# Attention and expert kernel: folds and small loads in other places, heads added in the projection, fp32 gate and output transposes, compares on VectorE

## The diff under test

- GpSimd folds the batch norm before all low parts instead of between the second and the fourth; TensorE, ScalarE and VectorE make its inputs before the first shift (bank 3 instead of 7).
- qw and kw are loaded by SP, the small vectors by ScalarE's queue, the group-norm vectors in one tile with the biases; vb and b2 are loaded to many partitions.
- VectorE no longer adds the high and low halves of the heads (`hw` to `on`); TensorE transposes both, against `pw` with doubled rows. The input goes into the same bank by a separate matmul ahead (`residual`, `residual_T`).
- `constants` is split: ScalarE adds the bias (`input_rows`), VectorE copies and fills at the start.
- The gate's input is transposed and multiplied in fp32 instead of as two fp16 parts.
- GpSimd's two compares for `comb` go to VectorE; its last part of `w1` comes after the dispatch compares, and the first half of the first expert layer waits for two parts instead of four.
- At the end yt is transposed instead of multiplied by the identity into a bank that holds t1; VectorE adds t1T and writes both halves of `osb`.
- The numbers of keep-warm matmuls change at several places.

```diff
-W = (8, 6, 0, 0, 4, 3, 2, 1, 3, 4, 2)      # keep-warm matmuls: opening (0, 1, 4), second attention (5 to 10)
+W = (8, 5, 0, 0, 4, 2, 2, 1, 0, 3, 2)
...
 @block.sync
 def _(sp):
     sp.dma_start(xview[0:C], chan).then_inc(s["d_x"], 16)
-    for k, v in enumerate((gn_w, gn_b)):
-        sp.dma_start(vecg[k:k + 1, :].rearrange("o (r c) -> o r c", r=2), row(v).unsqueeze(1).to_broadcast([1, 2, C])).then_inc(s["d_vecg"], 16)
+    for k, w in enumerate((qw, kw)):
+        sp.dma_start(wqk_n[k * C:(k + 1) * C, :].rearrange("o (r c) -> o r c", r=2), twice(w, [C, 2, C])).then_inc(s["d_wqk"], 16)
     sp.dma_start(xview[C:P], chan).then_inc(s["d_x2"], 16)
-    vq = vecs[:, :].rearrange("p (h r d) -> p h r d", h=2, r=REP)
-    for k, v in enumerate((qb, kb)):
-        src = v.rearrange("(p h d) -> p h d", p=HP, h=2).unsqueeze(2).to_broadcast([HP, 2, REP, DH])
-        sp.dma_start(vq[k * HP:(k + 1) * HP], src).then_inc(s["d_vec"], 16)
     sp.dma_start(wvp_n[0:C, :].rearrange("o (r c) -> o r c", r=2), twice(vw, [C, 2, C])).then_inc(s["d_wvp"], 16)
...
-    sp.dma_start(wvp_n[C:P, 0:C], pw).then_inc(s["d_wp"], 16)
+    for r in range(2):
+        sp.dma_start(wvp_n[C:P, :].rearrange("o (h r d) -> o h r d", h=HEADS, r=2)[:, :, r, :],
+                     pw.rearrange("o (h d) -> o h d", h=HEADS)).then_inc(s["d_wp"], 16)
...
+    layer1_fold()
+    layer1_scaled()
     for i in range(NI - 1):
         e_low_half(i)
-        if i == 1:
-            layer1_fold()
-        if i == 2:
-            layer1_scaled()
     weights_low(0)
...
-    gate_parts()
...
     rsqrt(1, 0)
     rsqrt(1, 1)
-    pool.wait_ge(s["x2_lo"], 1)
+    pool.wait_ge(s["disp_ok"], 2 * NCH)
     weights_low(3)
-    token_of(6)
-    token_of(7)
...
+    keep_warm(1, 3)
...
+    def residual(b):
+        pe.wait_ge(s["pj_in"], 3)
+        pe.wait_ge(s[("s_max", "e_ok")[b]], (NI - 1, NI)[b])
+        for c in range(CPB):
+            mm(bank[TB[b]][:, c * C:(c + 1) * C], xp[C:P, b, c * P:(c + 1) * P], ident2[C:P, 0, :], start=(c == 0), stop=False,
+               skip_group_check=True)
+    def residual_T(b):
+        pe.wait_ge(s["pj_in"], 3)
+        if b == 0:
+            pe.wait_ge(s["bn_Bs"], 1)
+            pe.wait_ge(s["w1_ok"], 1)
+        else:
+            pe.wait_ge(s["s_max"], NI)
+        mm(bank[XB[b]][:, 0:NTOK], ident2[C:P, :, :].rearrange("p r c -> p (r c)"), xp[C:P, b, :], start=True, stop=False,
+           skip_group_check=True)
     def out_proj(b):
-        pe.wait_ge(s["pj_in"], 3)
-        pe.wait_ge(s[("s_max", "e_ok")[b]], NI)
         pe.wait_ge(s["ot_ok"], b + 1)
         for c in range(CPB):
-            last = mm(bank[TB[b]][:, c * C:(c + 1) * C], otx[:, b, c * P:(c + 1) * P], pwi[:, 0, :], start=True, stop=True)
+            last = mm(bank[TB[b]][:, c * C:(c + 1) * C], ot[:, b, c * P:(c + 1) * P], pwt[:, 0, :], start=False, stop=True,
+                      skip_group_check=True)
         last.then_inc(s["t0_ok"], 1)
     def out_proj_T(b):
-        pe.wait_ge(s["bn_Bs"], 1)
-        pe.wait_ge(s["w1_ok"], 1)
         pe.wait_ge(s["ot_ok"], b + 1)
-        mm(bank[XB[b]][:, 0:NTOK], pwi[:, :, :].rearrange("p r c -> p (r c)"), otx[:, b, :], start=True,
-           stop=True).then_inc(s["t0T_ok"], 1)
+        mm(bank[XB[b]][:, 0:NTOK], pwt[:, :, :].rearrange("p r c -> p (r c)"), ot[:, b, :], start=False, stop=True,
+           skip_group_check=True).then_inc(s["t0T_ok"], 1)
...
     def t1_T(b):
-        pe.wait_ge(s[("t1_lo", "t1_lo2")[b]], 1)
-        for c in range(CPB):
-            last = nc.tensor.transpose(bank[AB[b]][:, 0:P].bitcast(F16)[:, c * P:(c + 1) * P], t1s[:, b * CPB + c, :], ident16[:, :])
+        pe.wait_ge(s["t1_ok"], b + 1)
+        for c in range(CPB):
+            last = nc.tensor.transpose(bank[AB[b]][0:C, c * P:(c + 1) * P], t1[:, b * CPB + c, :], ident[:, :])
         last.then_inc(s["t1_T"], 1)
     def gate(b):
-        pe.wait_ge(s["g16_ok"], 2)
         pe.wait_ge(s["t1T_ok"], b + 1)
         for c in range(CPB):
-            for k in range(2):
-                last = mm(bank[AB[b]][:, NTOK + c * NE:NTOK + (c + 1) * NE], t1T[:, b * NTOK + c * P:b * NTOK + (c + 1) * P],
-                          g16[:, k, :], start=(k == 0), stop=(k == 1))
+            last = mm(bank[AB[b]][:, NTOK + c * NE:NTOK + (c + 1) * NE], t1T[:, b * NTOK + c * P:b * NTOK + (c + 1) * P],
+                      gwc[0:C, :], start=True, stop=True)
...
     def first_layer(gr):
-        pe.wait_ge(s["w1e_ok"], 4)
+        pe.wait_ge(s["w1e_ok"], (2, 4)[gr])
...
     def combine(gr):
-        pe.wait_ge(s["comb_ok"], (EG, NE - 2)[gr])
-        if gr == 1:
-            pe.wait_ge(s["comb_ok2"], 2)
+        pe.wait_ge(s["comb_ok"], (EG, NE)[gr])
...
     scores(1)
-    keep_warm(2, 3)
+    layer1_weights()
+    keep_warm(2, 4)
...
+    pe.wait_ge(s["gwc_ok"], 1)
     scores_T(1)
...
             shift(step)
...
-            layer1_weights()
             project_low()
-        if step == 7:
-            keep_warm(1, 0)
-        if step == 6:
+        if step == 5:
             layer1_weights_2()
         if step >= 3:
...
-    keep_warm(2, 1)
+    residual(0)
+    residual_T(0)
     weighted(NI - 3)
-    keep_warm(1, 1)
+    keep_warm(1, 3)
     heads_T(0)
     weighted(NI - 2)
-    keep_warm(1, 1)
+    residual(1)
     out_proj(0)
     weighted(NI - 1)
     out_proj_T(0)
-    keep_warm(2, 1)
+    residual_T(1)
     heads_T(1)
     keep_warm(1, 3)
     out_proj(1)
...
-    keep_warm(5, 3)
+    keep_warm(2, 3)
     t1_T(0)
     keep_warm(2, 3)
...
-    keep_warm(2, 3)
+    keep_warm(3, 3)
     counts()
...
     combine(1)
     for b in range(B):
-        pe.wait_ge(s[("h_ok", "h_ok2")[b]], (1, EG)[b])
-        for c in range(CPB):
-            mm(bank[HB[0][b]][0:C, c * P:(c + 1) * P], t1[:, b * CPB + c, :], ident[:, :], start=(c == 0), stop=False,
-               skip_group_check=True)
-    for b in range(B):
         pe.wait_ge(s["ynum_ok"], b + 1)
         for c in range(CPB):
-            last = mm(bank[HB[0][b]][0:C, c * P:(c + 1) * P], yt[:, b * CPB + c, :], ident[:, :], start=False, stop=True,
-                      skip_group_check=True)
+            last = nc.tensor.transpose(bank[HB[0][b]][0:C, c * P:(c + 1) * P], yt[:, b * CPB + c, :], ident[:, :])
         last.then_inc(s["o_T"], 1)
...
-        a.dma_start(wqk_n[k * C:(k + 1) * C, :].rearrange("o (r c) -> o r c", r=2), twice(w, [C, 2, C])).then_inc(s["d_wqk"], 16)
-    a.dma_start(vbrow[0:1, :].rearrange("o (r c) -> o r c", r=NCH),
-                row(vb).unsqueeze(1).to_broadcast([1, NCH, C])).then_inc(s["d_vb"], 16)
+    for k, v in enumerate((gn_w, gn_b)):
+        a.dma_start(vecs[4 + k:5 + k, :].rearrange("o (r c) -> o r c", r=2), row(v).unsqueeze(1).to_broadcast([1, 2, C])).then_inc(s["d_vec"], 16)
+    vq = vecs[:, :].rearrange("p (h r d) -> p h r d", h=2, r=REP)
+    for k, v in enumerate((qb, kb)):
+        src = v.rearrange("(p h d) -> p h d", p=HP, h=2).unsqueeze(2).to_broadcast([HP, 2, REP, DH])
+        a.dma_start(vq[k * HP:(k + 1) * HP], src).then_inc(s["d_vec"], 16)
+    a.dma_start(vbb[:, :], row(vb).to_broadcast([P, C])).then_inc(s["d_vb"], 16)
...
+    def input_rows():
+        act.wait_ge(s["cols2_ok"], 1)
+        a.activation(xp[C:P, :, :], xd[C:P, :].rearrange("p (b n) -> p b n", b=B), ACT.Identity,
+                     bias=cols2[C:P, 0:1]).then_inc(s["pj_in"], 1)
...
     values_high()
+    layer1_weights()
     for step in range(NI + 1):
+        if step == NI - 1:
+            e_high(step - 1)
         if step < NI:
             exps(step)
         if step == 0:
             qk_high(1, 0)
-        if step >= 1:
+        if step >= 1 and step != NI - 1:
             e_high(step - 1)
         if step == 1:
             qk_high(1, 1)
         if step == 2:
-            layer1_weights()
             qk_last()
-        if step == 6:
+        if step == 4:
+            input_rows()
+        if step == 5:
             layer1_weights_2()
     heads_out(0)
...
     expert_weights(2)
+    expert_weights(3)
...
-    t1_high(0)
-    t1_high(1)
     t1_out(0)
     t1_out(1)
     x2_out()
     gate_exps()
-    expert_weights(3)
     slot_copies()
     dispatched(0)
...
     not_finite(1)
-    act.wait_ge(s["o_T"], B)
-    act.wait_ge(s["osb_ok"], 1)
-    a.activation(osb[:, 1, :], bank[HB[0][1]][0:C, 0:NTOK], ACT.Copy).then_inc(s["osb_ok"], 1)
...
         v.reciprocal(rinv[:, b, :].unsqueeze(2), heads[:, :, 2 * DH:VW]).then_inc(s["rinv_ok"], 1)
         dve.wait_ge(s["rinv_ok"], b + 1)
-        v.tensor_tensor(hw[:, b, :, :], heads[:, :, 0:2 * DH], rinv[:, b, :].unsqueeze(2).to_broadcast([P, CPB * HEADS, 2 * DH]),
-                        ALU.mult).then_inc(s["hw_ok"], 1)
-        dve.wait_ge(s["hw_ok"], b + 1)
-        v.tensor_reduce(on[:, b, :, :], hw[:, b, :, :].rearrange("p g (k d) -> p g d k", k=2), AX,
-                        ALU.add).then_inc(s["on_ok"], 1)
```

(128 more changed lines are left out.)

13 lines of the change are left out of this document (removed).

## The program it belongs to

```python
# stage 0
xn = group_norm(x, 8 groups) * gn_w + gn_b
q, k, v = conv1x1(xn, qw, qb), conv1x1(xn, kw, kb), conv1x1(xn, vw, vb)     # 4 heads of 16
attn = softmax(q.k / 4)
x = conv1x1(attn @ v, pw, pb) + x
t = tokens(x)                                                               # 2 x 256 x 64
# stage 1
h = layernorm(t); energy = (h Wq^T)(h Wk^T)^T; a = softmax(energy)
a = a / (1e-6 + a.sum(axis=1))
bn = gamma * ((h - a^T h) Wt^T + bt - bn_mean) * rsqrt(bn_var + 1e-5) + beta
t = t + h + relu(bn)
# stage 2
h = layernorm(t); logits = h @ gate_w + gate_b
idx, prb = argmax(softmax(logits)), its probability                          # one expert a token
pos = the token's number within its expert; kept = pos < 80
y = (relu(buf[expert] @ w1 + b1) @ w2 + b2)[idx, pos] * prb * kept
out = t + nan_to_num(y)                                                      # back to channels
```

## Baseline

| what | before |
|---|---|
| median of 3 runs | 66.23 us (66.15 to 66.47) |
| the profiled execution, its time | 66.13 us |
| its span in the profile | 64.3 us |
| TensorE matmul busy | 55.3 us, 86% |
| VectorE busy | 44.9 us, 70% |
| ScalarE busy | 34.7 us, 54% |
| GpSimd busy | 26.3 us, 41% |
| keep-warm matmuls (L454) | 55, 18.5 us |
| chain that ended last | PE 44%, DVE 18%, ACT 10%, POOL 7%, issue 7% |

### Its profile

The page is one execution under the profiler, slowest core; times in us unless marked ns, Lnnn a source line. Parts: engine busy times, 40 slices in busy tenths (PEclk is TensorE's granted clock), DMA queues, the critical chain, the costliest instruction groups (busy, mean ns, idle before and its releaser), DMA issues.

```text
span 64.3 us, 1438 instructions
## 1 busy us (share of the span) xinstructions
PE 55.3 (86%) x460; PEld 32.8 (51%) x460; DVE 44.9 (70%) x182; ACT 34.7 (54%) x88; POOL 26.3 (41%) x52
## 2 busy tenths in 40 slices
PE   3995999999999899696969699999798499999910
PEld 1334435444655576455544433493243279999700
DVE  4365980749699688889786690789779935995800
ACT  0085252644999866697654364872697066321120
POOL 6994400000043999753892429002802509900000
PEclk9999999999999999999999999999999558999998
DMA  0321100279996000000000000000000000000012
GB/s 0 113 44 49 31 21 1 26 208 199 202 202 166 10 0 0 0 0 5 0 0 10 0 0 0 0 0 0 0 0 0 10 0 0 10 0 10 0 30 52
DMA packets 3612, 2.25 MB, mean 35 GB/s; under 512 B 1163, under 2 KB 3603, under 8 KB 3604
## 3 DMA queue, kind: packets, MB, share of 16 engines
q1 hardware_dynamic: 3308, 2.09, 16.0%
q10 hardware_dynamic: 296, 0.07, 0.5%
HBM read 2.02 MB, written 0.13 MB: 33 GB/s over the span
## 4 chain that ended last, share of the span: by engine, by line
PE 44%; DVE 18%; ACT 10%; POOL 7%; issue 7%; SPq 5%; DMA 3%; DVEq 0%; ACTq 0%; POOLq 0%
PE bank L454 12%; PE bank L751 4%; ACT qkm L913 3%; PE bank L494 3%; PE bank L726 3%; PE bank L767 3%; DMA vecs<-in_L_conv_kb_dram 3%; POOL etl L362 3%; ACT eth L940 2%; SPq L284 2%; PE bank L740 2%; DVE disp L1372 2%; PE bank L873 2%; DVE etl L1188 2%; PE bank L610 2%
## 5 line engine op out<-in xcount | busy, mean ns | idle before, releaser
L454 PE MATMUL bank<-ones_bf 128*128 128x512 bf16 x55 | 18.5, 446 | 1.1 <-DVE ones_bf L1101 1.1
L362 POOL TENSOR_TENSOR etl<-e,eth 128x320 f16<-128x320 f32 (+1 forms) x7 | 5.3, 765 | 13.5 <-ACT eth L940 13.5
L454 PEld LDWEIGHTS bank<-ones_bf 128*128 128x128 bf16 x55 | 5.0, 108 | 7.4 <-issue 4.7
L1177 DVE TENSOR_REDUCE nmax<-bank 128x2 f32<-128x512 f32 x8 | 5.5, 690 | 2.3 <-PE bank L524 2.3
L413 POOL TENSOR_TENSOR w<-w,w 128x512 f16<-128x512 f32 x4 | 4.6, 1157 | 4.3 <-ACT w L1034 4.3
L934 ACT ACTIVATE e<-bank 128x512 f32<-128x512 f32 x8 | 4.8, 606 | 2.8 <-PE bank L547 1.4
L913 ACT ACTIVATE qkm<-bank,mcols,lomask 128x256 f16<-128x256 f32 x8 | 4.1, 564 | 2.0 <-PE bank L494 1.9
L940 ACT ACTIVATE eth<-e 128x512 f16<-128x512 f32 x8 | 5.0, 638 | 0.0
L1188 DVE TENSOR_TENSOR etl<-e,eth 128x192 f16<-128x192 f32 (+2 forms) x8 | 4.3, 552 | 0.3 <-ACT eth L940 0.2
L420 POOL TENSOR_SCALAR comb<-slotrow,slotid 80x512 f16<-80x512 f16 x2 | 3.3, 1640 | 2.4 <-ACT slotrow L1012 2.4
L1167 DVE SCALAR_TENSOR_TENSOR qk<-bank,cols,qkm 128x256 f16<-128x256 f32 x6 | 2.7, 479 | 1.7 <-ACT qkm L913 1.7
(11 more groups left out here) (218 smaller groups left out, 130.0 us busy)
## 6 DMA issues: line engine op xcount, KB each, us to landing
w<-in_L_ffn_w_dram SPq DMA_DIRECT2D x3, 512.0 KB, 7.1
xd<-in_x_dram SPq DMA_DIRECT2D x2, 128.0 KB, 2.8
out_dram<-osb SPq DMA_DIRECT2D x2, 64.0 KB, 2.0
wqk_n<-in_L_conv_qw_dram ACTq DMA_DIRECT2D x1, 32.0 KB, 2.6
wqk_n<-in_L_conv_kw_dram ACTq DMA_DIRECT2D x1, 32.0 KB, 2.4
wvp_n<-in_L_conv_vw_dram SPq DMA_DIRECT2D x1, 32.0 KB, 2.1
w1a_n<-in_L_attn_Wt_dram SPq DMA_DIRECT2D x1, 32.0 KB, 2.0
vecg<-in_L_conv_gn_w_dram SPq DMA_DIRECT2D x1, 0.5 KB
```

What stands on the lines that cost most here:

```text
L362: g.tensor_tensor(flat(etl, i)[:, z], flat(e32, i)[:, z], flat(eth, i)[:, z], ALU.subtract).then_inc(s["e_lo2"], 1)
L454: mm(bank[k][:, :], ones_bf[:, :], ones_bf[:, :].unsqueeze(1).to_broadcast([P, 4, P]), start=True, stop=True, skip_group_check=True)
L1177: v.tensor_reduce(nmax[:, i, :], two(bank[SBANK[i % 2]][:, :]), AX, ALU.max, negate=True).then_inc(s["s_max"], 1)
```

## Forecast, written ahead of the run

Chains between the engines, stage by stage, were taken to set the end. Terms 0.6 + 0.8 + 0.2 + 0.8 + 0.2 + 1.0 + 0.6 - 0.1 + 0.25 = 4.35 us gave 61.9 from 66.2; allowing leakage, 62.2 us, range 60.9 to 64.2.

## Timing with the edit

The edit saved 4.0% of the run time.

| what | before | changed |
|---|---|---|
| median of 4 runs each | 66.33 us (66.15 to 66.47) | 63.85 us (63.37 to 65.31) |
| ratio | | 0.960, 95% interval 0.953 to 0.968 |
| the profiled execution, its time and span | 66.13 and 64.3 us | 64.06 and 61.7 us |
| TensorE matmul busy | 55.3 us | 50.9 us |
| GpSimd busy | 26.3 us | 22.0 us |

The change is faster by 2.5 us, in the range given (60.9 to 64.2), and 1.65 us above the 62.2 us forecast.

What follows compares the result with a forecast made beforehand.

Steps and rivals of the forecast that it cites:

- Three keep-warm matmuls hold the second transposes; 0.8 us.: Second attention: three keep-warm matmuls held TensorE to 39.08 us after the inputs were done at 38.09; removing them saves 0.8 us.
- ScalarE's 1.3 us behind GpSimd should go.: First attention: ScalarE's 1.3 us wait behind GpSimd's low parts goes with the fold moved ahead; net 0.6 us saved.
- The 0.6 us charged for the addition on ScalarE: First attention: ScalarE takes over the 64x512 addition, a cost of about 0.6 us set against the saved wait.
- Dropping the reduces saves 0.8 us.: Attention heads: the 425 ns reduce adding the halves, once per image and both on the path, goes; 0.8 us saved.
- The opening saves 0.2 us.: Opening: one keep-warm matmul goes, but the loads swap queues; 0.2 us saved.
- charged at 0.5 us: First attention: TensorE makes the small transposes before the first shift, about 0.5 us later.
- The gate without its splitting saves 0.2 us.: Gate: GpSimd's two powers and ScalarE's four normalizations still follow one another, so leaving out the splitting gives about 0.2 us.
- The compares shrink by 1.0 us and the clock may hold, 0.6 us.: Experts: eight dispatch compares take 1.7 instead of 2.69 us, 1.0 us saved; if the clock holds, 0.6 us more.
- Two transposes at the end save 0.25 us.: End: two transposes replace the matmuls that turn both images, which took 1.18 us; 0.25 us saved.

## Afterwards

### Why the forecast was right in direction and too large

The measured 2.5 us has two causes: saved work, 1.1 to 1.3 us by stages and at most 1.7 us by the fastest executions, and for the rest TensorE's clock. The saved work is mainly of two kinds: three fewer keep-warm matmuls ahead of the second transposes in the second attention, and dispatch compares that no longer run beside a GpSimd subtraction. In stages compared at nearly the same clock it comes to 0.78 us in the second attention, 0.6 to 0.75 us in the expert stage, 0.40 us in the first attention and its heads, 0.14 us behind the gated outputs, 0.03 us ahead of the compares, less 0.82 us lost in the opening: 1.1 to 1.3 us. In a later comparison on one chip the fastest executions were 1.74 us apart (6 and 11 executions) and the medians 1.51 us.

The first comparison's further 0.7 to 1.4 us is put down to the clock. All four executions of the kernel before lay at its long end there (66.15 to 66.47 us), where on other chips it also reached 64.84 and 64.27 us. In the two profiled executions the last write of the output ended 2.9 us earlier, and the clock's part of that can be seen: about 1.0 us in the opening (first exponentials at 15.68 us, where the same opening took 14.65 and 14.73 us in two other executions) and about 0.7 us in the expert stage (1.41 us less in all, with 3.4 us of low clock before and none in the changed kernel). That this share is the clock's is read from the traces; no run held the clock fixed. So it is in part luck that the time lay in the stated range: with the saved work alone, 1.1 to 1.7 us, it would have been 64.6 to 65.2 us, outside it.

Point by point:

- **"Three keep-warm matmuls hold the second transposes; 0.8 us."** Right. With the smaller keep-warm numbers alone in the kernel before, the stage took 6.82 instead of 7.57 us.
- **"ScalarE's 1.3 us behind GpSimd should go."** The wait went, the time did not: the eight exponentials took 11.92 us from first to last, 12.07 before. This step failed. With the bias addition and the residual left out ScalarE waited 2.0 us for TensorE's shifts: another wait had stood behind the removed one. GpSimd's work also stretched VectorE's once: a subtraction on two values a partition took 0.75 us instead of 0.15 beside it, ahead of the sixth exponentials. The 0.6 us charged for the addition on ScalarE cost nothing either.
- **"Dropping the reduces saves 0.8 us."** The saving was there, but the sum had no term for the residual. The input is now added by fp32 matmuls of its own, 0.65 to 0.70 us a group, in TensorE's order between the heads. Leaving them out shortened the path from the last exponentials to the last head transposes from 4.38 to 3.52 us; before it was 4.63. So 0.25 us was left of 0.8. Without the residual 0.52 us of the 0.86 us reached the second attention's exponentials: the next wait there was VectorE's, beside GpSimd's subtraction of weight parts.
- **"The opening saves 0.2 us."** It lost. In the two runs whose opening was the kernel before's the first exponentials began at 14.65 and 14.73 us, with half-rate keep-warm matmuls to 10.2 us; the changed kernel, at half rate to 10.5 us, began at 15.51. Of this 0.8 us, 0.4 came before the projections, where the value bias landed later, and 0.47 are the small transposes put ahead of the first shift, charged at 0.5 us. The changed kernel's profile still began its exponentials 0.17 us before the one of the kernel before, which had lost about 1.0 us to the half rate. Loading the value bias as one row again let TensorE, at full rate, wait for the norm instead, and gained nothing that could be resolved.
- **"The gate without its splitting saves 0.2 us."** From the second attention's exponentials to the first compare it took 9.38 instead of 9.41 us. GpSimd's two powers (1.42 us) and ScalarE's four normalizations (1.43 us) still follow one another, as the prediction said, but nothing of the 0.2 us came.
- **"The compares shrink by 1.0 us and the clock may hold, 0.6 us."** The compares took 1.79 instead of 2.69 us. The order of the whole stage saved 0.6 to 0.75 us at nearly equal clock: part of it was paid back to the displaced subtraction (two combine compares took 0.99 instead of 0.60 us). The profiled stage did gain about the 0.6 us counted for the clock, but by luck, as that was no property of the change: with the expert stage's order alone the clock fell earlier and for longer, 6.8 us, and the kernel still differed from before by less than the noise (ratio 0.986, 0.967 to 1.006).
- **"Two transposes at the end save 0.25 us."** From the first gated output to the last write of the output tile it took 2.82 instead of 2.96 us.

On GpSimd's collision with VectorE the GPSIMD Engine Reference of the Trainium skill (section 1, Specifications) says that the two share their interfaces to SBUF, and that VectorE's instructions in a 2-port mode or with two SBUF inputs are those that contend. The traces agree that they disturb one another: the first dispatch compare took 1.20 us beside a GpSimd subtraction and 0.30 us without, and a subtraction of two small SBUF operands 0.75 us beside one. In which mode the compare ran no trace shows. The compare, min, median and max of the eight in ns, in the kernel before and in the changed one:

```profile
L1372 DVE TENSOR_SCALAR disp<-slotno,slot x8: 291/294/1197, 49.4 to 51.8; 128x320 f16<-128x320 f16 x8
...
L1334 DVE TENSOR_SCALAR disp<-slotno,slot x8: 298/298/303, 48.0 to 49.5; 128x320 f16<-128x320 f16 x8
```

### What to carry to other kernels

A wait that the profile names is worth its time only down to the next one behind it: ask what the released engine would wait for next before pricing it. When an addition moves from a vector engine into TensorE's accumulation, its matmuls (fp32 ones above all) stand in TensorE's order, and the term belongs in the sum. Where single executions spread by more than the effect, compare stages at the same clock and the fastest executions, not one pair of medians.

### What the runs showed of the hardware

- TensorE's clock fell in different places in executions of nearly the same program. In the expert stage the kernel before lost it from 50.2 to 53.6 us and the same kernel with fewer keep-warm matmuls from 48.0 to 54.9 us. The changed kernel kept it from 10.7 to 58.4 us, and with one wait of GpSimd moved it fell at 46.2 us, before that wait could matter. TensorE was 87% busy from 45 to 50 us before its fall in the kernel before and 93% in the changed one, where it held. The page TensorE: Matmul & The Clock Gate of the Trainium skill (Part 1) says that the moment of a change depends on where the monitor's free-running window lies and differs from run to run of one kernel. The traces agree: in two executions of the same changed kernel the recorded clock fell in the opening at 7.2 us and at 8.3 us.
- The granted clock of the profile is not the whole story. In the kernel before it reads 1.00 from 0 to 12 us, yet its chain of waits has eight 128x256 matmuls at 214 ns each:

```profile
10.34 1.71 PE bank L494 x8
```

  In the changed kernel's chain the same eight took 114 ns each:

```profile
10.75 0.91 PE bank L467 x8
```

  With GpSimd's wait moved, the changed kernel ran them in a stretch recorded at half clock (8.6 to 12.1 us), and they took 214 ns each again:

```profile
9.59 1.71 PE bank L467 x8
```

  So 214 ns is the rate of the lower level, 1.2 GHz, and 114 ns nearly that of 2.4 GHz. The 0.8 us between the first two openings comes from the clock and not from the change.
